# Layer 1's turned features leave PSUM in two pieces, one for each bank

### What does this kernel compute?

```python
def layer(h, params):              # the second network: the kernel's layers 2 and 3
    u = jnp.einsum('bid,bjd->bij', h, h) / temper
    a = jax.nn.softmax(u, axis=-1)
    delta = a * adjacency_matrix
    attn = delta / (jnp.sum(delta, axis=-1, keepdims=True) + 1e-10)
    hl, hs, hr = h @ wl.T + b_l, h @ ws.T + b_s, h @ wr.T + b_r
    ctx = (attn * upper) @ hl + diag(attn)[..., None] * hs + (attn * lower) @ hr
    return relu(layernorm(ctx) * g + beta)

x = _layernorm(x + first_network(x, adj), axis=-1)    # layers 0 and 1
x = _layernorm(x + second_network(x, adj), axis=-1)   # layers 2 and 3
```

### What was edited?

ScalarE's copy and VectorE's subtraction of layer 1's turned features are each split into one of 512 columns (the first bank) and one of 256 (the second). A new semaphore, `first_bank_free`, counts the subtractions of the first bank; `turn_free` now counts those of the second. Layer 2's score product waits for the former before its first write, for the second piece of hi before its third 128 features, and for `turn_free` before its first product with a lo part. Values of layer 2 wait for hi in the same two steps.

```diff
+TURNED = list(TURN_AT)
...
+        first_bank_free = sem("first_bank_free")
...
                 elif k == 0:
-                    pe.wait_ge(turn_hi, TURN_HI_AT[i, (TURN, l - 1, s, 0)] + 1)
+                    pe.wait_ge(turn_hi, 2 * TURN_HI_AT[i, (TURN, l - 1, s, 0)] + 1)
+                elif k == KC - 1:
+                    pe.wait_ge(turn_hi, 2 * TURN_HI_AT[i, (TURN, l - 1, s, 0)] + 2)
...
             def score_convolution(i, item):
                 _, l, s, _ = item
-                if TURN_AT[i, item]:
+                last_turn = TURNED[TURN_AT[i, item] - 1]
+                if plain(last_turn[1][1]):
+                    pe.wait_ge(first_bank_free, TURN_HI_AT[last_turn] + 1)
+                    if TURN_AT[i, item] > 1:
+                        pe.wait_ge(turn_free, TURN_AT[i, item] - 1)
+                else:
                     pe.wait_ge(turn_free, TURN_AT[i, item])
...
                 if plain(l):
-                    nc.scalar.copy(hi, turn_ps[:, 0:KC * S]).then_inc(turn_hi, 1)
+                    for at in (slice(0, BANK), slice(BANK, KC * S)):
+                        nc.scalar.copy(hi[:, at], turn_ps[:, at]).then_inc(turn_hi, 1)
...
                 elif plain(l):
-                    dve.wait_ge(turn_hi, TURN_HI_AT[i, item] + 1)
-                    vec.tensor_tensor(lo, turn_ps[:, 0:KC * S], hi, ALU.subtract).then_inc(turn_free, 1)
+                    for n, (at, free) in enumerate(((slice(0, BANK), first_bank_free), (slice(BANK, KC * S), turn_free))):
+                        dve.wait_ge(turn_hi, 2 * TURN_HI_AT[i, item] + n + 1)
+                        vec.tensor_tensor(lo[:, at], turn_ps[:, at], hi[:, at], ALU.subtract).then_inc(free, 1)
```

### What did one profiled run look like?

One profiled execution on the slowest core, in us unless ns is written; L12 is line 12 of the kernel. 1 busy time (PEld: TensorE's weight loads), 2 busy tenths in 40 slices (PEclk: granted clock), 3 DMA queues, 4 the chain that ended last, 5 costly groups with the idle time before them and its releaser, 6 DMA issues.

```text
span 2035.9 us, 36195 instructions
## 1 busy us (share of the span) xinstructions
PE 1997.6 (98%) x12996; PEld 1974.5 (97%) x12996; DVE 1528.4 (75%) x4398; ACT 1082.4 (53%) x2373; POOL 204.7 (10%) x425
## 2 busy tenths in 40 slices
PE   7999999999999999999999999999999999999996
PEld 6999999999999999999999999999999999999996
DVE  5867778687777777777677786777867777777776
ACT  4564654646455465555645556455464645546454
POOL 1001010010100101011010100101001010010100
PEclk9999999999999999999999999999999999999999
DMA  5210010101101011010010101001010110101100
GB/s 198 67 44 21 18 60 18 48 24 32 40 17 55 17 32 40 17 55 18 31 40 17 55 24 40 24 17 56 24 47 24 32 40 17 55 17 32 40 1 16
DMA packets 62255, 74.68 MB, mean 37 GB/s; under 512 B 3840, under 2 KB 61824, under 8 KB 61952
## 3 DMA queue, kind: packets, MB, share of 16 engines
q1 hardware_dynamic: 62080, 72.37, 11.1%
HBM read 59.77 MB, written 12.58 MB: 36 GB/s over the span
## 4 chain that ended last, share of the span: by engine, by line
PE 94%; DVE 3%; ACT 1%; DMA 1%; issue 1%; SPq 0%; POOL 0%; ACTq 0%; DVEq 0%; POOLq 0%
PE gemm_ps L391 47%; PE ctx_ps L525 17%; PE gemm_ps L438 12%; PE turn_ps L391 7%; PE gemm_ps L443 6%; PE turn_ps L507 3%; DMA x_mid<-w_dram 1%; DVE hT L750 1%; PE turn_ps L494 1%; ACT hT L628 1%; DVE small L841 0%; DVE w_lo L729 0%; DVE proj L738 0%; DVE arena L903 0%; SPq L339 0%
## 5 line engine op out<-in xcount | busy, mean ns | idle before, releaser
L391 PE MATMUL gemm_ps<-w_hi,hT 128*128 128x384 f32 x3072 | 845.2, 339 | 4.9 <-ACT gemm_ps L605 4.9
L391 PEld LDWEIGHTS gemm_ps<-w_hi,hT 128*128 128x128 f32 x3072 | 562.1, 188 | 7.1 <-ACT gemm_ps L605 6.1
L391 PE MATMUL gemm_ps<-w_lo,hT 128*128 128x384 f32 x1536 | 519.3, 338 | 0.0
L1031 POOL TENSOR_TENSOR small<-small,exps 128x2 f32<-128x2 f32 x192 | 142.2, 741 | 1742.3 <-DVE small L959 723.2
L525 PE MATMUL ctx_ps<-val,probsT 128*128 128x386 f32 x1344 | 311.5, 340 | 0.8 <-DVE probsT L795 0.6
L610 ACT CAST proj<-gemm_ps 128x512 fp32r<-128x512 f32 x192 | 112.7, 587 | 345.1 <-PE gemm_ps L443 345.1
L438 PE MATMUL gemm_ps<-hT,w_hi 128*128 128x256 f32 x1152 | 283.6, 283 | 6.4 <-ACT hT L624 6.4
L391 PEld LDWEIGHTS gemm_ps<-w_lo,hT 128*128 128x128 f32 x1536 | 289.0, 188 | 0.0
L438 PE MATMUL gemm_ps<-hT,w_lo 128*128 128x256 f32 x1152 | 283.3, 282 | 0.0
L605 ACT COPY gemm_ps<-bias_rows 128x384 f32<-128x384 f32 x512 | 240.5, 487 | 18.8 <-DVE val L738 17.8
L525 PEld LDWEIGHTS ctx_ps<-val,probsT 128*128 128x128 f32 x1344 | 239.3, 189 | 3.3 <-DVE probsT L795 1.0
(11 more groups left out here) (95 smaller groups left out, 2684.0 us busy)
## 6 DMA issues: line engine op xcount, KB each, us to landing
x_in<-x_dram SPq DMA_DIRECT2D x32, 384.0 KB, 3.2
out_dram<-arena SPq DMA_DIRECT2D x32, 384.0 KB, 2.4
arena<-xT_dram SPq DMA_DIRECT2D x30, 384.0 KB, 3.2
adj<-adj_dram SPq DMA_DIRECT2D x32, 256.0 KB, 2.7
adjT<-adjT_dram SPq DMA_DIRECT2D x32, 256.0 KB, 3.1
sym<-side_dram SPq DMA_DIRECT2D x32, 256.0 KB, 3.7
x_mid<-w_dram SPq DMA_DIRECT2D x28, 192.0 KB, 2.5
arena<-w_dram SPq DMA_DIRECT2D x8, 192.0 KB, 4.5
```

The source lines that it names most:

```text
L391: ins = nc.tensor.matmul(out, st, mv, start=(fresh and done == 0), stop=(done == len(first + last) - 1), skip_group_check=not fresh)
L1031: gp.tensor_tensor(dst, src, exponent, ALU.pow).then_inc(pow_done, 1)
```

### How long did it take before?

| what | value |
|---|---|
| time, median of 3 runs | 2038.09 us (2038.08 to 2040.69) |
| profiled execution, its own time | 2037.62 us |
| its span | 2035.9 us |
| granted clock of TensorE, mean | 0.997 |
| TensorE products busy | 1997.6 us (98%) |
| TensorE weight loads busy | 1974.5 us (97%) |
| VectorE busy | 1528.4 us (75%) |
| ScalarE busy | 1082.4 us (53%) |
| GpSimd busy | 204.7 us (10%) |
| chain that ended last: TensorE, VectorE, ScalarE | 94%, 3%, 1% |

### Did it help?

About level: a run takes 0.37% less time than it did.

The changed kernel takes 2031.15 us (median of 6 runs, 2029.86 to 2033.7); the kernel before takes 2038.82 us (median of 6, 2038.08 to 2041.0). The ratio is 0.9963, with a 95% interval of 0.9952 to 0.9973: 7.7 us faster by the medians, 0.37%.

A forecast was written before the change was run, and what follows sets the result against it. TensorE, busy 98% of the span, was taken as the bound, each wait lost. Winning 0.48 us of 0.52, less up to 0.05, gave 7 to 7.7 us in 16 pairs: 2030.9 us, range 2028.5 to 2035.5.

The forecast's parts named there:

- The gain forecast by the working: Layer 2's first score product in each pair: net 0.43 to 0.48 us a pair, 7 to 7.7 us in 16 pairs.
- its weight loader's wait of 0.52 us for the first stream's split features: TensorE at layer 2's first score product: 0.52 us, sixteen times, 8.4 us in all, the most that can be won.
- The prediction's sum: Scores' weight load near 1080.33 instead of 1080.81 us: 0.48 us of the 0.52, less up to 0.05 us a pair.
- VectorE starts 0.2 us sooner, and its first piece is 0.27 us shorter: First stream's turn: VectorE starts at 1079.61 instead of 1079.80 us; first subtraction ends near 1080.29 instead of 1080.76.
- VectorE's own score product of layer 1: Before the first subtraction: it holds VectorE until 1079.61 us, while the first copy ends near 1079.56.
- Up to 0.05 us a pair may come back: Fourth product of layer 2's scores: second subtraction ends near 1080.7 us, about when asked for, returning up to 0.05 us.
- The sum's upper end, 7.7 us: Gain over 16 pairs at 0.48 us a pair, with nothing coming back at the fourth score product.
- The two pieces cost 0.15 us more on either engine at 32 turns: ScalarE and VectorE at each of 32 turns: about 0.15 us more each; the timeline leaves the context about 0.3 us, nothing counted.
- The way to the slower side: Context behind each of 32 turns waits on longer ScalarE and VectorE work, 0.3 us each; near 2042 us; slower 0.03.

### Why was the prediction right?

The prediction was 2030.9 us (2028.5 to 2035.5) with a chance of 0.82 for faster; measured was 2031.15 us. That the two lie 0.25 us apart is partly luck: the forecast took 7.2 us off a median of 2038.09 us, while 7.7 us were won from a median that six runs put at 2038.82 us, and single runs of the changed kernel lie up to 2.6 us from their median. The gain forecast by the working, 7 to 7.7 us, is what can be judged. Point by point (a pair is two samples worked on in turn, the first and the second stream; the split features are layer 1's turned features, copied out of PSUM by ScalarE as hi and subtracted by VectorE as lo):

- *TensorE bounds the kernel there, and its weight loader's wait of 0.52 us for the first stream's split features, once a pair, is all that can be won.* Right. In the trace before the wait is 8.4 us in sixteen; in the trace after it is no longer listed, and from the first to the last turn of layer 1 (TensorE's transposes, a stretch that holds all 16 pairs) the profiled execution is 7.3 us shorter. **The main cause of the 7.7 us is this: the scores' first weight load comes 0.48 us sooner in each of 16 pairs (1.36 us after the copy begins, where it was 1.84 us), because it now waits for 512 subtracted columns instead of 768, and they are begun sooner.** 16 x 0.48 us is 7.7 us. Of the 0.52 us, 0.04 us stays: the first subtraction ends at the moment (1080.43 us in the pair looked at) at which the loader has done its weights of the values before (1080.44 us).
- *The pieces alone don't give it; waiting for the first bank does.* The prediction's sum rested on this, and it held. With both engines in pieces but the scores waiting for the second subtraction, the wait was 6.0 us and the ratio 0.9997 (0.9988 to 1.0005), against 0.9963 for the full change. The change takes its unit of release from the tile's banks. The Trainium skill, "PSUM — Partial Sum Buffer", section "PSUM bank collisions raise a hardware error", says that engines must be kept apart bank by bank, not address by address; by that rule the scores, 512 columns wide, need just the first bank and can be written while VectorE reads the second. The trace after has this: TensorE's score products begin at 1080.61 us, and VectorE reads the second bank until 1080.76 us. No run here puts two engines into one bank.
- *VectorE starts 0.2 us sooner, and its first piece is 0.27 us shorter.* Right: it starts 0.62 us after the copy begins, not 0.83 us, and the piece takes 688 ns, not 957 ns. Taken apart, the subtraction in pieces alone gave 0.26 us a pair (wait 4.2 us, one run of 2033.05 us on another chip), and the copy in pieces adds the other 0.22 us. The copy in pieces without the other makes the kernel slower: a wait of 9.4 us and a ratio of 1.0014 (1.0006 to 1.0023). The prediction named VectorE's own score product of layer 1 as what holds the start; it and ScalarE's first piece (589 ns) both end within 0.03 us of it, so by these rows either alone would hold it there.
- *Up to 0.05 us a pair may come back when the fourth score product asks for the second subtraction.* It didn't. The 18 weight loads of the scores took 2.22 us in the pair looked at, as before the change, and their products 2.15 us in the chain after, which is what the second stream's, with no wait ahead of them, took before the change. The sum's upper end, 7.7 us, was the one that came.
- *The two pieces cost 0.15 us more on either engine at 32 turns, and this falls into slack.* Right. Measured: 0.17 us on ScalarE ((31.0 - 25.6) / 32) and 0.15 us on VectorE. The Trainium skill, "VectorE: DVE Perf Modes", section "The TRN2 errata — SBUF-src ops pay a fixed extra latency per instruction", gives (N + 151) / 0.96 ns for the float32 addition of two tensors. Taken over to this subtraction, an estimate by that page, it makes 957, 691 and 424 ns for 768, 512 and 256 columns; the trace has 957, 688 and 415. In the trace the second instruction adds 688 + 415 - 957 = 146 ns of busy time, but the two back to back take 1.02 us, since they overlap by 0.08 us. With the second stream's turn whole again, the ratio was 0.9962, against 0.9963 for the full change: its pieces cost nothing that can be seen. The context behind the first stream's scores starts on time: the hi part of its values is ready half a microsecond ahead of it, and the lo part about 0.3 us ahead of the product that asks for it, which is the slack that the prediction had read.
- *The way to the slower side was that this slack is short, with the kernel ending near 2042 us.* It wasn't short: the context's 12 products took 2.12 us in the chain, with no gap before them, as they did before the change. The time named for it doesn't come out of its own terms either: 32 x 0.3 us more than 2038.1 us, less the 7 to 7.7 us won, is 2040.0 to 2040.7 us.

What the prediction had no term for is the scatter of single executions, about as large as some of the effects measured: from 2029.86 to 2033.7 us for the changed kernel, and from 2036.73 to 2044.14 us for the kernel before, in 29 executions. Compared at one granted clock, 0.996, the medians are 2038.35 and 2030.66 us, 7.7 us apart.

### What carries over to other kernels?

When an engine waits for a tile to be emptied only in order to write over part of it, look at which banks it writes and reads first, and let it wait for that part: here that was 4.6 of 7.3 us, from the first to the last turn of layer 1 (with the wait for the whole tile left in, 2.7 us were won). In a chain of two engines the cut that pays by itself is that of the last engine, whose first piece releases the waiting one: 0.26 us of the 0.48 us a pair. Cutting the first engine as well adds the other 0.22 us, as it lets the last one start sooner; cutting the first alone made the chain 0.06 us longer. Look also at what the waiting engine has left to do: here its own earlier work ended when the first piece was released, so smaller pieces could win some 0.04 us a pair at most. Cut only where the profile shows a wait: the stream with 18 products between producer and reader gained nothing from it, and lost nothing that can be seen.

### What did the runs show of the hardware?

**A ScalarE copy with an increment of two starts later.** A copy that adds 2 to its semaphore started about 0.06 us later than one that adds 1, 0.08 to 0.10 us after the last transpose instead of 0.03 to 0.05 us: 12.9 us of idle time in front of 32 copies, against 11.1 to 11.2 us in the kernels with increments of one, whether whole or in pieces. With the whole copy and the subtraction in pieces, and the increment set back from two to one, the scores' wait fell from 5.0 to 4.2 us. That run also dropped one of TensorE's two waits on the semaphore, but the changed kernel has both waits with increments of one and no late copy. In the kernel with the first stream alone in pieces both kinds stand side by side: each of the 16 whole copies with the increment of two started 0.08 to 0.09 us after the last transpose, each of the first stream's with increments of one 0.03 to 0.05 us after it. Why the chip does so was not tried.

**The scatter goes with the clock at the two ends.** Within one kernel the time follows the mean granted clock of the execution: the kernel with one whole copy, an increment of two and the subtraction in pieces took 2034.16 to 2035.41 us in six executions at 0.996 and 0.997, and 2039.78 to 2041.43 us in five at 0.992. From 100 to 1900 us the granted clock is 1.00 in each trace. What differs is the start (from 20 to 40 us the granted clock was 0.91 in the kernel before and 0.66 in the changed one) and the end of the last pair, where TensorE's work is sparse. Windows of the changed kernel: full work, the two last stretches with work, and after the last product:

```profile
1983.40:1993.40 10.00, 10.00 (x62) 9.96 (x61) 6.82 (x26) 5.82 (x15) 0.89 (x2) 1.00 0.00 0
2003.40:2013.40 10.00, 6.24 (x32) 5.11 (x32) 7.58 (x22) 4.76 (x12) 0.00 (x0) 1.00 0.00 1
2013.40:2023.40 10.00, 5.00 (x27) 4.38 (x26) 6.28 (x20) 1.79 (x3) 1.89 (x3) 0.98 0.10 39
2023.40:2033.40 10.00, 0.00 (x0) 0.00 (x0) 3.09 (x10) 1.31 (x2) 0.89 (x2) 0.50 0.10 39
```

And of the kernel that awaits both pieces and the one with a single subtraction, both 50 to 60 us after the last turn of layer 1:

```profile
2014.90:2024.90 10.00, 6.64 (x27) 5.85 (x27) 4.93 (x15) 2.28 (x5) 0.88 (x2) 0.77 0.10 39
```

```profile
2021.10:2031.10 10.00, 8.39 (x27) 7.60 (x27) 3.54 (x12) 2.02 (x4) 0.89 (x2) 0.59 0.10 39
```

The 27 products there take 6.6 and 8.4 us of TensorE instead of 5.0 us in the changed kernel, and the stretch from the last turn to the end is 70.9 and 72.4 us instead of 68.6 us. With no product the granted clock of the changed kernel is 0.50, the lower of the two levels (1.2 GHz); with sparse ones it was 0.98 there, and 0.77 and 0.59 in the other two. The Trainium skill, "TensorE: Matmul & The Clock Gate", section "Part 1: The HAM clock gate", says that the lower level is the idle state and that activity releases it, which agrees with these rows. Only one execution of each kernel has a trace, so that the other executions differ at the same places is not shown. Whether the awaited piece or the single subtraction makes the low stretch likelier, or it fell so by chance, stays open: most of the executions of these two kernels had a clock of 0.993 or 0.994, most of the others' 0.995 or 0.996 (five of the twelve with one copy and an increment of two had 0.992). The kernel before also waits for the whole tile and mostly had 0.995 or 0.996.
